# A decoder block's q and k projected dimension-major: four parts a tensor in scratch, rows read as overlapping ranges, v in nine columns

### What does this kernel compute?

```python
def attn(x):                      # self-attention, 16 heads, d = 8
    q, k, v = split(x @ w_qkv)    # per head
    q, k = rope(q), rope(k)       # halves of the 8 channels are swapped and signed
    return merge(softmax(q @ k.T * d ** -0.5) @ v) @ w_proj + b_proj

def xattn(x, ctx):                # the same heads, causal and padding mask, no rope
    q, k, v = x @ Wq.T, ctx @ Wk.T, ctx @ Wv.T
    return merge(softmax(masked(q @ k.T / sqrt(d))) @ v) @ Wo.T

x = x + attn(layernorm(x))
x = x + xattn(layernorm(x), ctx)
x = x + experts(layernorm_free(x))   # top 2 of 8: silu(x w1) * (x w3) @ w2, weighted
```

### What was edited?

q and k are projected with the dimension before the head on partitions: the columns of `w_qkv` and the rows of the turned cross weights are permuted, and the cos and sin tables are loaded permuted. A tile then holds four slots a tensor (q: hi, hi, mid, lo; k: lo, mid, hi, hi). ScalarE writes both copies of hi in one instruction and VectorE's copies of repeated parts are gone. Scratch is laid out as part, dimension, then (head, token), so that one row of a read is a run of 16 x 128 bfloat16 (4096 bytes), and the write goes out in pieces of 256 bytes. The six slots come from overlapping ranges: q as three windows of two parts, k as two windows of three. v is kept in nine columns a head, with no clear of its tile. The loads of the constants are split into four, and three copies on VectorE reorder the weights.

```diff
@@ constants and scratch
+PARTS = 4
-        cos_t = consts[:, C_COS:C_COS + P]
-        sin_t = consts[:, C_SIN:C_SIN + P]
+        trig = sb("trig", [P, 2 * P], F32)
+        cos_t, sin_t = trig[:, 0:P], trig[:, P:2 * P]
-        wswap = sb("wswap", [P, 2 * P], F32)
+        wqk = sb("wqk", [P, 4, P], F32)
-        parts = sb("parts", [P, 2, 16, P], BF16)
+        parts = sb("parts", [P, 2, 2 * PARTS, P], BF16)
-        v_aug = sb("v_aug", [P, NB, NH, 32], F32)
+        v_aug = sb("v_aug", [P, NB, NH, DH + 1], F32)
-        scratch = nc.dram_tensor("scratch", (NA, 2, P, SLOTS, P), BF16, kind="Internal").ap()
+        scratch = nc.dram_tensor("scratch", (NA, 2, PARTS, DH, NH * P), BF16, kind="Internal").ap()
+        def both_hi(tile):
+            return tile.rearrange("p (x s) t -> p x s t", s=2)[:, 0:4:3]
+        def hi(tile):
+            return tile[:, 0:7:6, :]
+        def mid(tile):
+            return tile[:, 2:6:3, :]
+        def lo(tile):
+            return tile[:, 3:5, :]
@@ SyncE: loads, reads and writes
                 if i == 0:
-                    sp.dma_start(consts[:], const).then_inc(in_const, 16)
+                    sp.dma_start(consts[:, 0:C_COS], const[:, 0:C_COS]).then_inc(in_const, 16)
                     sp.dma_start(wqkv_sb[:], w_qkv).then_inc(in_wqkv, 16)
+                    sp.dma_start(consts[:, C_IOTA:NCONST], const[:, C_IOTA:NCONST]).then_inc(in_small, 16)
+                    sp.dma_start(trig[:], const[:, C_COS:C_IOTA].rearrange("(h d) c -> d h c", d=DH)).then_inc(in_trig, 16)
+            def windows(n, t, count):
+                first = scratch[n, t, 0:count]
+                rows = count * DH
+                return bass.AP(tensor=first.tensor, offset=first.offset,
+                               ap=[[DH * NH * P, SLOTS // count], [NH * P, rows], [1, NH * P]])
             def read_rows(n):
                 sp.wait_ge(written[n], 16)
-                for t, to in enumerate((q_rows, k_rows)):
-                    sp.dma_start(to[0:QK_ROWS, n % NB, :, :],
-                                 scratch[n, t].rearrange("(h d) s t -> (d s) h t", d=DH)).then_inc(stacked[n], 16)
+                for t, (to, count) in enumerate(((q_rows, 2), (k_rows, 3))):
+                    sp.dma_start(to[0:QK_ROWS, n % NB, :, :], windows(n, t, count)).then_inc(stacked[n], 16)
                 sp.wait_ge(lo_done if n < NB else lox_done, n % NB + 1)
-                sp.wait_ge(rep_done if n < NB else repx_done, n % NB + 1)
-                sp.dma_start(scratch[n].rearrange("a p s t -> p a (s t)"),
-                             tile[:, 0:2 * SLOTS, :].rearrange("p (a s) t -> p a (s t)", a=2)).then_inc(written[n], 16)
+                sp.dma_start(scratch[n].rearrange("a s d (h t) -> (d h) (a s) t", t=P),
+                             tile).then_inc(written[n], 16)
@@ TensorE
-                for i, w in enumerate((wqkv_sb[:, 0:P], wqkv_sb[:, P:2 * P], wswap[:, 0:P], wswap[:, P:2 * P])):
-                    mm = pe.matmul(bank[:, i * P:(i + 1) * P], w, x1T[:, p, :], start=True, stop=True)
+                for i in range(4):
+                    mm = pe.matmul(bank[:, i * P:(i + 1) * P], wqk[:, i, :], x1T[:, p, :], start=True, stop=True)
-                    mm = pe.matmul(bank_r[n % 2][32 * j:32 * j + 32, g * P:(g + 1) * P],
+                    mm = pe.matmul(bank_r[n % 2][32 * j:32 * j + DH + 1, g * P:(g + 1) * P],
                                    v_aug[:, n % NB, g * GH + j, :], probs[:, u % PR, j * P:(j + 1) * P],
                                    start=True, stop=True)
@@ ScalarE
-                act.activation(parts[:, p % 2, 0:9:8, :], qk_f[:, p % 2], ACT.Copy).then_inc(hi_done, 1)
+                act.activation(both_hi(parts[:, p % 2]), qk_f[:, p % 2].unsqueeze(2).to_broadcast([P, 2, 2, P]), ACT.Copy)\
+                    .then_inc(hi_done, 1)
+                if i == 2:
+                    act.activation(wxT[:, 0:2, :].rearrange("p a (d h) -> p a h d", d=DH),
+                                   bank_m[:, 0:2 * P].rearrange("p (a h d) -> p a h d", a=2, d=DH), ACT.Copy)
+                    act.activation(wxT[:, 2:4, :], bank_m[:, 2 * P:4 * P].rearrange("p (a t) -> p a t", a=2), ACT.Copy)\
+                        .then_inc(turned, 1)
-            act.memzero(v_aug[:, 0:HB].rearrange("p b h c -> p (b h c)")).then_inc(v_zero[0], 1)
@@ VectorE
-            def repeat(tile):
-                by8 = tile.rearrange("p (a s) t -> p a s t", a=2)
-                dve.tensor_copy(by8[:, :, 1:3, :], by8[:, :, 0:1, :].to_broadcast([P, 2, 2, P]))
-                return dve.tensor_copy(tile[:, 5:12:6, :], tile[:, 3:8:4, :])
-            dve.tensor_copy(dst[:, :, 0, :], src[:, :, 1, :])
-            dve.tensor_copy(dst[:, :, 1, :], src[:, :, 0, :]).then_inc(w_swapped, 1)
+            src = wqkv_sb[:, 0:2 * P].rearrange("p (a h d) -> p a d h", a=2, d=DH)
+            dst = wqk[:].rearrange("p a (d h) -> p a d h", d=DH)
+            dve.tensor_copy(dst[:, 0:2], src)
+            dve.tensor_copy(dst[:, 2:4, 0:DH // 2], src[:, :, DH // 2:DH])
+            dve.tensor_copy(dst[:, 2:4, DH // 2:DH], src[:, :, 0:DH // 2]).then_inc(w_swapped, 1)
+            dve.wait_ge(in_trig, 16)
             rope(0, start_banks[0])
@@ GpSimd
-            pool.wait_ge(in_const, 16)
+            pool.wait_ge(in_small, 16)
             inverse_std(norm_groups[0], 1)
             inverse_std(norm_groups[1], 2)
-            pool.memset(v_aug[:, HB:NB], 0.0).then_inc(v_zero[1], 1)
```

More of the change, by code:

```diff
@@ L146, in decoder_block @@
         rest = sb("rest", [P, 2, 2, P], F32)
-        parts = sb("parts", [P, 2, 16, P], BF16)
+        parts = sb("parts", [P, 2, 2 * PARTS, P], BF16)
         rest_x = sb("rest_x", [P, 2, 2, P], F32)
-        parts_x = sb("parts_x", [P, 2, 16, P], BF16)
+        parts_x = sb("parts_x", [P, 2, 2 * PARTS, P], BF16)
         q_rows = sb("q_rows", [ROWS, NB, NH, P], BF16)
         k_rows = sb("k_rows", [ROWS, NB, NH, P], BF16)
-        v_aug = sb("v_aug", [P, NB, NH, 32], F32)
+        v_aug = sb("v_aug", [P, NB, NH, DH + 1], F32)
         neg_max = sb("neg_max", [P, 2, NH], F32)
@@ L180, in decoder_block @@
         w1_sb, w3_sb = w13_sb[:, :, 0, :], w13_sb[:, :, 1, :]
-        scratch = nc.dram_tensor("scratch", (NA, 2, P, SLOTS, P), BF16, kind="Internal").ap()
-        in_const, in_mask, in_wqkv, in_ctx = sem("in_const"), sem("in_mask"), sem("in_wqkv"), sem("in_ctx")
+        scratch = nc.dram_tensor("scratch", (NA, 2, PARTS, DH, NH * P), BF16, kind="Internal").ap()
[7 more added lines that the diff above has]
+            return tile[:, 3:5, :]
+        in_const, in_trig, in_small, in_mask, in_wqkv, in_ctx = sem("in_const"), sem("in_trig"), sem("in_small"), sem("in_mask"), sem("in_wqkv"), sem("in_ctx")
         in_wx, in_proj, in_gate = sem("in_wx"), sem("in_proj"), sem("in_gate")
@@ L193, in decoder_block @@
         fresh_zero, fresh_one = sem("fresh_zero"), sem("fresh_one")
-        v_zero, v_one = [sem("v_zero0"), sem("v_zero1")], sem("v_one")
+        v_one = sem("v_one")
         w_swapped, turn_ready, turned = sem("w_swapped"), sem("turn_ready"), sem("turned")
@@ L201, in decoder_block @@
         qkv_ready, rope_done, v_ready, v_taken = sem("qkv_ready"), sem("rope_done"), sem("v_ready"), sem("v_taken")
-        sum_done, hi_done, rest_done, mid_done, lo_done, rep_done = (
-            sem("sum_done"), sem("hi_done"), sem("rest_done"), sem("mid_done"), sem("lo_done"), sem("rep_done"))
+        sum_done, hi_done, rest_done, mid_done, lo_done = (
+            sem("sum_done"), sem("hi_done"), sem("rest_done"), sem("mid_done"), sem("lo_done"))
         qkvx_ready, hix_done, vx_taken = sem("qkvx_ready"), sem("hix_done"), sem("vx_taken")
-        restx_done, midx_done, lox_done, repx_done = sem("restx_done"), sem("midx_done"), sem("lox_done"), sem("repx_done")
+        restx_done, midx_done, lox_done = sem("restx_done"), sem("midx_done"), sem("lox_done")
         written = [sem(f"written{n}") for n in range(NA)]
@@ L592, in copy_v @@
                 act.wait_ge(v_ready, half + 1)
-                act.wait_ge(v_zero[half], 1)
                 act.activation(v_aug[:, half * HB:(half + 1) * HB, :, 0:DH],
@@ L600, in hi_self @@
                     act.wait_ge(written[p - 2], 16)
-                act.activation(parts[:, p % 2, 0:9:8, :], qk_f[:, p % 2], ACT.Copy).then_inc(hi_done, 1)
+                act.activation(both_hi(parts[:, p % 2]), qk_f[:, p % 2].unsqueeze(2).to_broadcast([P, 2, 2, P]), ACT.Copy)\
+                    .then_inc(hi_done, 1)
             def mid_self(p):
                 act.wait_ge(rest_done, p + 1)
-                act.activation(parts[:, p % 2, 3:8:4, :], rest[:, p % 2], ACT.Copy).then_inc(mid_done, 1)
+                act.activation(mid(parts[:, p % 2]), rest[:, p % 2], ACT.Copy).then_inc(mid_done, 1)
             def hi_cross(m):
@@ L613, in hi_cross @@
                     act.wait_ge(written[NB + m - 2], 16)
```

(58 more changed lines are left out.)

### What does the profiler show before the change?

The page is one execution under the profiler, slowest core; times in us unless marked ns, Lnnn a source line. Parts: engine busy times, 40 slices in busy tenths (PEclk is TensorE's granted clock), DMA queues, the critical chain, the costliest instruction groups (busy, mean ns, idle before and its releaser), DMA issues.

```text
span 219.6 us, 5107 instructions
## 1 busy us (share of the span) xinstructions
PE 194.6 (89%) x1812; PEld 152.9 (70%) x1812; DVE 155.4 (71%) x457; ACT 104.4 (48%) x228; POOL 97.3 (44%) x149
## 2 busy tenths in 40 slices
PE   0589447977999999999999979999999999999993
PEld 0489345755777677767666646687888889888893
DVE  6788966666888787888898865565755645555554
ACT  7344533356676567666646655442227332222320
POOL 7552361659222212755656675155443344433300
PEclk9999955799999999999999985699999999999999
DMA  5717768764288776757755472000000001000001
GB/s 163 196 56 156 136 177 134 146 145 75 90 147 152 155 152 99 153 118 139 150 84 145 148 222 71 0 0 1 3 0 0 3 0 48 0 3 0 0 1 48
DMA packets 39210, 19.31 MB, mean 88 GB/s; under 512 B 26682, under 2 KB 38914, under 8 KB 39186
## 3 DMA queue, kind: packets, MB, share of 16 engines
q1 hardware_dynamic: 37826, 17.03, 36.9%
q10 hardware_dynamic: 1360, 1.97, 3.0%
HBM read 11.35 MB, written 6.82 MB: 83 GB/s over the span
## 4 chain that ended last, share of the span: by engine, by line
PE 63%; DVE 9%; POOL 3%; issue 2%; ACT 1%; DVEq 0%
PE bank_r L467 12%; PE bank_r L425 7%; PE bank_a L388 5%; PE bank_b L405 5%; PE bank_b L453 4%; PE bank_b L455 3%; PE bank_b L454 3%; PE bank_a L454 3%; PE bank_a L455 3%; PE bank_a L453 3%; PE bank_m L535 3%; PE bank_a L392 2%; PE bank_m L508 2%; PE bank_n L554 2%; DVE neg_max L770 1%
## 5 line engine op out<-in xcount | busy, mean ns | idle before, releaser
L770 DVE TENSOR_REDUCE neg_max<-bank_a 128x4 f32<-128x512 f32 x64 | 43.0, 676 | 2.8 <-PE bank_a L388 2.8
L697 ACT ACTIVATE probs<-bank_b 128x512 f32<-128x512 f32 x64 | 37.7, 598 | 12.7 <-PE bank_b L405 12.2
L467 PEld LDWEIGHTS bank_r<-w_sb,hid 128*128 128x128 f32 x256 | 30.7, 192 | 1.2
L467 PE MATMUL bank_r<-w_sb,hid 128*128 128x128 f32 x256 | 31.1, 275 | 0.0
L388 PE MATMUL bank_a<-k_rows,q_rows 96*128 96x128 bf16 x256 | 26.0, 231 | 4.8 <-DMA k_rows<-scratch 4.8
L425 PE MATMUL bank_r<-probs,v_aug 128*32 128x128 f32 x512 | 28.8, 299 | 0.0
L645 ACT ACTIVATE silu_sb<-bank_a 128x512 f32<-128x512 f32 x16 | 9.6, 598 | 36.0 <-PE bank_a L455 36.0
L405 PE MATMUL bank_b<-q_rows,k_rows 96*128 96x128 bf16 x256 | 26.5, 229 | 0.0
L1088 POOL TENSOR_SCALAR_AFFINE_SELECT probs<-probs 128x512 f32<-128x512 f32 x32 | 20.7, 657 | 12.8 <-ACT probs L697 12.6
L388 PEld LDWEIGHTS bank_a<-k_rows,q_rows 96*128 96x128 bf16 x256 | 17.9, 103 | 9.6 <-DMA k_rows<-scratch 5.2
L405 PEld LDWEIGHTS bank_b<-q_rows,k_rows 96*128 96x128 bf16 x256 | 19.9, 103 | 4.7 <-issue 0.6
(11 more groups left out here) (146 smaller groups left out, 402.2 us busy)
## 6 DMA issues: line engine op xcount, KB each, us to landing
q_rows<-scratch SPq DMA_DIRECT2D x16, 192.0 KB, 3.9
k_rows<-scratch SPq DMA_DIRECT2D x16, 192.0 KB, 4.6
scratch<-parts_x SPq DMA_DIRECT2D x8, 384.0 KB, 4.2
w_sb<-in_L_ffn_w_dram SPq DMA_DIRECT2D x12, 256.0 KB, 3.6
scratch<-parts ACTq DMA_DIRECT2D x5, 384.0 KB, 3.7
scratch<-parts SPq DMA_DIRECT2D x3, 384.0 KB, 3.9
q_rows<-fresh_rows SPq DMA_DIRECT2D x8, 72.0 KB
ctx_sb<-in_ctx_dram SPq DMA_DIRECT2D x1, 512.0 KB, 4.6
```

Of the source, the lines that this page charges most:

```text
L467: mm = pe.matmul(bank_r[k % 2][:, bb * P:(bb + 1) * P], hid[:, k % 2, c, bb * P:(bb + 1) * P], w2_sb[:, k % NE, c, :], start=(c == 0), sto ...
L697: act.activation(probs[:, u % PR, :], bank_b[u % 2][:, :], ACT.Exp, scale=SCALE)\
L770: dve.tensor_reduce(neg_max[:, n % 2, g * GH:(g + 1) * GH], bank_a[u % 2][:, :].rearrange("p (h k) -> p h k", h=GH), AX.X, ALU.max, negate ...
```

### What were the times without the change?

| | before |
|---|---|
| median of three executions | 220.52 us |
| profiled execution, its own time | 221.65 us |
| its span in the profile | 219.6 us |
| busy: TensorE, its weight loads, VectorE, ScalarE, GpSimd | 89%, 70%, 71%, 48%, 44% |
| DMA packets, bytes | 39210, 19.31 MB; 26682 packets under 512 bytes |

### Did it help?

New time over old: 1.279, so slower.

The change makes the kernel slower: 284.33 us (280.56 to 287.12, four executions) against 220.55 us, a ratio of 1.279 with a 95% interval of 1.270 to 1.288. Ratios and their intervals here use only the executions within 1.5% of the fastest of the same kernel (after the change 280.56 and 283.47 us). The profiled execution took 285.18 us, its span 283.1 us, the mean granted clock 0.819 (before 0.945).

A forecast was written before the change was run, and what follows sets the result against it. Bounds: scratch round trips in the start, TensorE from about 55 to 125 us. Gains of 4 (wait), 1 (clock), 1 (copies) and 0.5 (weight loads) less 0.5 (start) make 6 us: 214.5 us, range 209.5 to 219.

The forecast's parts named there:

- a read in 2.5 us, near the quickest landing in the trace: Self-attention start: a read from scratch lands in about 2.5 us, so each round trip loses some 2 us.
- 4 were to be gained: TensorE's wait before the score matmul at 34.49 us: two round trips stand behind it, giving 4 us.
- from 55 us on TensorE is the bound and transfers are hidden: From about 55 to 125 us TensorE sets the pace; VectorE's copies reach the chain about once, 1 us at most.
- The rival named: Scratch writes: 256-byte pieces make a write take about 6 us, eating the reads' gain, 222 us; chance of slower 0.08.
- A shorter stall: TensorE near 34.49 us, at about half speed: a shorter wait also spares part of that stretch, 1 us.
- The half-products of v: Middle of the kernel: nine columns instead of 32 shorten weight loads, 0.5 us for 64 units.
- The dearer first microseconds: Kernel start: strided weight copies, two more loads and a wider first ScalarE copy cost 0.5 us.

### Why was the prediction wrong?

**The main cause.** The prediction took fewer and longer runs to mean a faster read, about 2.5 us. What decided was on how many DMA engines a read runs. The change tells its source as 3 windows (q) or 2 windows (k) outermost, and 2.3 to 2.6 packets were in flight at a time where there are 16 engines: the share of busy DMA engines stood at 0 to 2 tenths for over 5 us. A write issued right behind the reads shows the same: 13 sixteenths of its packets went through at once and 3 sixteenths waited. In self-attention a q and a k read together landed 9.2 to 10.9 us after their issue in the change (15.7 us where they stood behind another pair), and 4.7 to 6.4 us before. Told as one transfer a window, 16 or 24 rows outermost, with everything else as in the change, the kernel took 214.7 us in place of 284.33. With a gap of one row behind each part, which alone forces 2 or 3 blocks outermost again, it took 278.86 us. Splitting q alone gave 254.12 us, k alone 242.92 us. The Trainium skill ("DMA: Bandwidth & Descriptors", section "Why a DMA increments its semaphore by 16 and not by 1") says that the number of engines is the largest up to 16 that divides both sides' slowest dimension. These runs agree with it: by that rule the busiest engine carries 40, 40, 27, 20 and 7 of the 96 packets of a pair for 284.33, 278.86, 254.12, 242.92 and 214.7 us.

**Step that failed: a read in 2.5 us, near the quickest landing in the trace.** The scratch transfers of the kernel before landed after medians of 3.7 to 4.6 us; the quickest landing, 2.5 us, was of a write, the first one, with 128 partitions outermost, and its time didn't carry over to a read told as 3 or 2 windows. With 40 packets of 159 ns on one engine a pair of reads needs 6.4 us before anything else. The third sequence's scores have two round trips behind them, each a write to scratch and the reads back; they started 13.4 us later, where 4 were to be gained. The 2.5 us were not reached with the reads spread either: there a pair landed 3.3 to 5.1 us after its issue.

**Step that failed: from 55 us on TensorE is the bound and transfers are hidden.** That held for a loop of write and reads below TensorE's 6.6 us an attention. At 10.4 us the loop became the chain of work that ended last (DMA 43% of it). It runs once an attention, so the last of 16 reads starts 59.7 us later than before. The write was caught in it too. Alone, the first write of the change landed 2.6 us after its issue; behind the reads writes took a median of 8.6 to 8.9 us, because their last packets waited until the reads ended. With the reads spread out, writes landed in 3.0 us.

**The rival named was the wrong one.** The way to a loss that was named, a write slow by its 256-byte pieces, was to cost 1.5 us. The trace has 17 ns for such a packet, and the same pieces landed in 3.0 us once the reads were spread. A loss was foreseen in the writes, by the size of a piece; it lay in the reads, by the shape of the transfer, and at 63.8 us was some 40 times as large.

**The clock was counted the wrong way.** A shorter stall was to give back 1 us of half speed. The stalls became longer: the mean granted clock fell from 0.945 to 0.819, and the same 1812 matmuls were busy for 26.2 us more, two fifths of the 63.5 us by which the span grew. The other 37.3 us are TensorE's idle time.

**What came out once the reads were spread, and how far by luck.** With one transfer a window the kernel was 2.7% faster than before (interval 1.9 to 3.6%): 214.7 us, near the 214.5 us that was predicted for the change itself. That the sum is so near is in part luck. The third sequence's scores started 3.8 us earlier, for 4 predicted from quicker reads. But that sequence's reads gained only 0.7 us, 5.1 in place of 5.8 us from issue to landing of both, and the first sequence's reads 0.2 us. Of the rest 1.6 us is the quicker landing of the third sequence's write, 2.8 in place of 4.4 us, and 1.5 us is that this write was issued earlier. The half-products of v took 0.34 us in place of 0.36, which would be 1.3 us over 64 units if each counted, for 0.5 predicted. The dearer first microseconds did not come: the first read was issued 0.9 us earlier (16.43 against 17.34 us), for 0.5 us later predicted. How the rest of the gain divides was not measured apart.

### What carries over to other kernels?

Before fewer bytes or longer runs are counted as a gain, read the outermost dimension of both sides of the transfer: the same rows lost 28% when told as 3 and 2 windows outermost, and gained 2.7% when told as 16 and 24 rows outermost. The sign in this profile was a chain of DMA waits (43%) while the DMA row stood at 1 to 2 tenths; cutting the transfers so that many rows stand outermost was worth its more issues, five a sequence in place of two. A transfer on few engines also held up the write that shared them, so a slow write in the list need not be slow by itself.

### What did the runs show of the hardware that was not expected?

Two transfers of 192 KB, each in 48 packets of 4096 bytes, kept two or three DMA engines busy at 159 ns a packet. In self-attention the pair landed 9.2 to 10.9 us after its issue, later than two transfers of 768 packets of 256 bytes spread out, 4.7 to 6.4 us. A write issued just behind such reads moved 13 sixteenths of its packets in a burst and landed only when the reads did, after a median of 8.6 to 8.9 us in place of 2.6 us alone, whether ScalarE's queue issued it or SyncE's, which also issued the reads. Issuing was dearer for transfers with few blocks outermost. For q, SyncE needed a median of 612 ns for 64 KB with 2 blocks outermost and 416 ns with 16 rows; for k, 697 ns for 96 KB with 3 blocks and 390 ns with 24 rows.
